# A third norm whose sums are gathered by adding DMAs and by VectorE instead of by TensorE

## The edit

Tile 0 keeps its path. From tile 1 on:

- GpSimd issues 32 DMAs a tile that copy or add each chunk of gelu's output (bf16, 128 x 512) from `g_sb` into one of two fp32 sums of 128 x 512, even chunks into `rs3_t` and odd ones into `rm3_t`. The first of each copies, the others add, and each waits for the one before it on the same sum. The first two wait until the projection of the tile before has been evacuated.
- ScalarE squares all 32 chunks, each one step after its gelu, into four slots of `gsq`. VectorE adds the squares into `sum_sq` (fp32), where it added the outputs before; it squares no chunk.
- VectorE scales a chunk when its DMA has landed and its square is made, instead of when its block of `stat3` is done.
- `stat3` on TensorE is left for tile 0 alone. After the feed VectorE adds the two sums, ScalarE rounds the sum of squares and the sum of outputs to bf16, VectorE makes their remainders, and TensorE gathers both sums over partitions with two matmuls each (`gather3`, in the place of `spread3`).
- Two semaphores of small loads at the start become one.

```diff
-    sum_g = qi[:, :].bitcast(F32)
+    sum_sq = qi[:, :].bitcast(F32)
...
     def gsq_at(k, h):
 
-        n, b = h % 4, "GRGSRGSG"[h // 4] if k else "G"
-        if b == "S":
-            return (stx, stq)[n // 2][:, n % 2 * T:n % 2 * T + T]
-        return ch(r3_b if b == "R" else gsq, n)
+        return ch(gsq, h % 4)
 
     def gsq_free(E, k, h):
 
             if q:
                 E.wait_ge(p_st3, q)
         elif q == 0:
-            E.wait_ge(p_st3, k * 8)
-        elif q == 1:
-            E.wait_ge(v_ev, k * ND)
-        elif q == 3:
-            if k + 1 < NSUP:
-                E.wait_ge(p_bc[1], k + 1)
-            else:
-                E.wait_ge(p_bc[2], k)
+            E.wait_ge(p_bc[3], k)
         else:
-            E.wait_ge(p_st3, k * 8 + (0, 0, 1, 0, 2, 3, 4, 6)[q])
+            E.wait_ge(v_ssq, (k - 1) * (NH - 1) + max(h - 4, 1))
 
 
     behind = lambda k: 6 if k else 0
-
-    ST3_AT = {6: (0,), 10: (1,), 18: (2, 3), 26: (4, 5)}
...
+        for k in range(1, NSUP):
+            for h in range(NH):
+                c, n = h % 2, (k - 1) * (NH // 2) + h // 2
+                E.wait_ge(a_gelu, k * NH + h + 1)
+                if h < 2:
+                    E.wait_ge(v_ev, k * ND)
+                    E.dma_start((rs3_t, rm3_t)[c], ch(g_sb, h)).then_inc(d_g[c], 16)
+                else:
+                    E.wait_ge(d_g[c], 16 * n)
+                    E.dma_start((rs3_t, rm3_t)[c], ch(g_sb, h), accum_op=ALU.add).then_inc(d_g[c], 16)
...
-        def stat3(k, b):
-            E.wait_ge(v_gs, 4 * b + 4 if k == 0 else NH + (k - 1) * NH // 2 + 2 * b + 2)
-            if k:
-                E.wait_ge(a_gs, (k - 1) * NH // 2 + 2 * b + 2)
+        def stat3(b):
+            E.wait_ge(v_gs, 4 * b + 4)
             if b == 0:
-                E.wait_ge(a_mb[2], k + 1)
-                E.wait_ge(v_var[2], k + 1)
-            if k:
-                for j in range(4):
-                    m = E.matmul(pS[32 * j:32 * j + 32, :], ones_bf[:, 0:32], gsq_at(k, 4 * b + j),
-                                 start=(b == 0), stop=(b == NH // 4 - 1))
-                m.then_inc(p_st3, 1)
-                return
...
-                if k:
-                    for b in ST3_AT.get(h, ()):
-                        stat3(k, b)
...
-        def spread3(k):
-            E.wait_ge(v_mix[3], k + 1)
+        def gather3(k):
+            E.wait_ge(a_mb[2], k + 1)
             E.wait_ge(v_var[2], k + 1)
             if k == 0:
+                E.wait_ge(v_mix[3], 1)
                 spread(3, rs3_t, pS, pQ)
                 return
-            E.matmul(pQ[:, :], ones_bf[:, :], ch(halves(rs3_t), 1), start=True, stop=True)
-            E.wait_ge(a_ghi, k)
-            E.matmul(pS[:, :], ones_bf[:, :], ch(g_parts, 0), start=True, stop=False)
-            E.wait_ge(v_glo, k)
-            E.matmul(pS[:, :], ones_bf[:, :], ch(g_parts, 1), start=False, stop=True).then_inc(p_bc[3], 1)
+            for n, b, parts in ((1, pQ, gsq), (2, pS, g_parts)):
+                E.wait_ge(a_ghi, 2 * k - 2 + n)
+                E.wait_ge(v_g, 3 * k - 2 + n)
+                for j in range(2):
+                    m = E.matmul(b[:, :], ones_bf[:, :], ch(parts, j), start=(j == 0), stop=(j == 1))
+            m.then_inc(p_bc[3], 1)
...
                 if e == 0:
-                    if k > 1:
-                        stat3(k - 1, NH // 4 - 2)
-                    stat3(k - 1, NH // 4 - 1)
+                    if k == 1:
+                        stat3(NH // 4 - 1)
                 elif e == 1:
-                    spread3(k - 1)
+                    gather3(k - 1)
...
-        y_part(k, 0, 0, 16)
-        stat3(k, NH // 4 - 2)
-        stat3(k, NH // 4 - 1)
-        y_part(k, 0, 16, NH)
-        spread3(k)
+        y_part(k, 0, 0, NH)
+        gather3(k)
...
+        def rounded_sq(k):
+            E.wait_ge(v_ssq, k * (NH - 1))
+            E.activation(ch(gsq, 0), sum_sq, AF.Copy).then_inc(a_ghi, 1)
+
         def rounded_g(k):
-            E.wait_ge(v_sg, k * (NH - 1))
-            E.wait_ge(p_st3, k * 8 + 5)
-            E.activation(ch(g_parts, 0), sum_g, AF.Copy).then_inc(a_ghi, 1)
+            E.wait_ge(v_g, 3 * k - 2)
+            E.activation(ch(g_parts, 0), rs3_t, AF.Copy).then_inc(a_ghi, 1)
+
+        def square3(k, h):
+            E.wait_ge(a_gelu, k * NH + h + 1)
+            gsq_free(E, k, h)
+            E.activation(gsq_at(k, h), ch(g_sb, h), AF.Square).then_inc(a_gs, 1)
...
-                if k and h % 2:
-                    E.wait_ge(a_gelu, k * NH + h + 1)
-                    gsq_free(E, k, h)
-                    E.activation(gsq_at(k, h), ch(g_sb, h), AF.Square).then_inc(a_gs, 1)
+                if k and h:
+                    square3(k, h - 1)
...
-                if e == 0:
-                    E.wait_ge(p_st3, k * 8)
-                    if k == 1:
-                        qa_fc_done(E, FC_PLACE.index("R0"))
-                    else:
-                        E.wait_ge(v_ev, (k - 1) * ND)
+                if e == 0 and k == 1:
+                    E.wait_ge(p_st3, 8)
+                    qa_fc_done(E, FC_PLACE.index("R0"))
                     sums_out(3, pS, rs3_t)
+                elif e == 0:
+                    rounded_g(k - 1)
...
             if k > 1:
-                rounded_g(k - 1)
+                rounded_sq(k - 1)
...
+        rounded_sq(NSUP - 1)
         rounded_g(NSUP - 1)
-        E.wait_ge(p_st3, NSUP * 8)
-        E.wait_ge(v_ev, (NSUP - 1) * ND)
-        sums_out(3, pS, rs3_t)
...
-        def add_g(k, h):
-
-            E.wait_ge(a_gelu, k * NH + h + 1)
+        def add_sq(k, h):
+
+            E.wait_ge(a_gs, (k - 1) * NH + h + 1)
             if h > 1:
-                E.wait_ge(v_sg, (k - 1) * (NH - 1) + h - 1)
+                E.wait_ge(v_ssq, (k - 1) * (NH - 1) + h - 1)
             elif k > 1:
-                E.wait_ge(a_ghi, k - 1)
-            E.tensor_tensor(sum_g, ch(g_sb, 0) if h == 1 else sum_g, ch(g_sb, h), ALU.add).then_inc(v_sg, 1)
-
-        def g_remainder(k):
-
-            E.wait_ge(a_ghi, k)
-            E.tensor_tensor(ch(g_parts, 1), sum_g, ch(g_parts, 0), ALU.subtract).then_inc(v_glo, 1)
+                E.wait_ge(a_ghi, 2 * k - 2)
+            E.tensor_tensor(sum_sq, gsq_at(k, 0) if h == 1 else sum_sq, gsq_at(k, h), ALU.add).then_inc(v_ssq, 1)
+
+        def sums_of_g(k):
+
+            for c in range(2):
+                E.wait_ge(d_g[c], 16 * k * (NH // 2))
+            E.tensor_tensor(rs3_t, rs3_t, rm3_t, ALU.add).then_inc(v_g, 1)
+            E.wait_ge(a_ghi, 2 * k - 1)
+            E.tensor_tensor(ch(gsq, 1), sum_sq, ch(gsq, 0), ALU.subtract).then_inc(v_g, 1)
+            E.wait_ge(a_ghi, 2 * k)
+            E.tensor_tensor(ch(g_parts, 1), rs3_t, ch(g_parts, 0), ALU.subtract).then_inc(v_g, 1)
 
         def gscale(k, h):
-            if h % 4 == 0:
-                E.wait_ge(p_st3, k * 8 + h // 4 + 1)
+            if k:
+                E.wait_ge(d_g[h % 2], 16 * ((k - 1) * (NH // 2) + h // 2 + 1))
+                E.wait_ge(a_gs, (k - 1) * NH + h + 1)
+            elif h % 4 == 0:
+                E.wait_ge(p_st3, h // 4 + 1)
             E.tensor_scalar_mul(ch(g_sb, h), ch(g_sb, h), lnw_pp[:, h:h + 1]).then_inc(v_sc, 1)
...
-                if k and h >= 2:
-                    add_g(k, h - 1)
-                if k == 0 or h % 2 == 0:
+                if k and h >= 3:
+                    add_sq(k, h - 2)
+                if k == 0:
                     gsquare(k, h)
                 if h >= 4 + behind(k):
                     gscale(k, h - 4 - behind(k))
...
             if k:
-                add_g(k, NH - 1)
+                add_sq(k, NH - 2)
+                add_sq(k, NH - 1)
...
-                    if k > 1:
-                        g_remainder(k - 1)
-                    mixed(3, k, pS, rs3_t)
+                    if k == 1:
+                        mixed(3, 1, pS, rs3_t)
+                    else:
+                        sums_of_g(k - 1)
```

More of the change, by code:

```diff
@@ L230, in build_nc @@
     d_x = [[sem(f"d_x{k}{c}") for c in range(ND)] for k in range(2)]
-    d_lam, d_lnw, d_lnb = sem("d_lam"), sem("d_lnw"), sem("d_lnb")
+    d_lam, d_ln = sem("d_lam"), sem("d_ln")
     d_wr = [sem(f"d_wr{e}") for e in range(ND)]
@@ L235, in build_nc @@
     d_re = {z: sem("d_r" + z) for z in dict.fromkeys(RELOAD.values())}
+    d_g = [sem("d_g0"), sem("d_g1")]
     d_y = [sem(f"d_y{d}") for d in range(ND)]
@@ L267, in build_nc @@
     v_q, v_qm, v_scan, v_x1 = sem("v_q"), sem("v_qm"), sem("v_scan"), sem("v_x1")
-    v_sg, v_glo, a_ghi = sem("v_sg"), sem("v_glo"), sem("a_ghi")
+    v_ssq, v_g, a_ghi = sem("v_ssq"), sem("v_g"), sem("a_ghi")
     v_gs, v_sc, v_ev0, v_ev = sem("v_gs"), sem("v_sc"), sem("v_ev0"), sem("v_ev")
@@ L349, in sync @@
         E.dma_start(lam_pp[:, :], LAM[:, :]).then_inc(d_lam, 16)
-        E.dma_start(lnw_pp[:, :], LNW[:, :]).then_inc(d_lnw, 16)
-        E.dma_start(lnb_pp[:, :], LNB[:, :]).then_inc(d_lnb, 16)
+        E.dma_start(lnw_pp[:, :], LNW[:, :]).then_inc(d_ln, 16)
```

(65 more changed lines are left out.)

## The computation

```python
# x: (16, 2048, 1024) fp32
def layernorm(x): return (x - mean(x)) / sqrt(var(x) + 1e-5)

# first half: a gated linear recurrence along the sequence
xn = layernorm(x)
r = sigmoid(xn @ W_r.T); i = sigmoid(xn @ W_i.T)
log_a = 8 * r * log_sigmoid(lambd)
a = exp(log_a); b = sqrt(max(1 - exp(2 * log_a), 0)) * (i * xn)
h[t] = a[t] * h[t-1] + b[t]
x = x + h

# second half: ternary weights, a norm over the 4096 hidden values
def absmean(W): g = mean(abs(W)) + 1e-6; return sign(W) * min(round(abs(W) / g), 1)
u = gelu(layernorm(x) @ absmean(W_fc).T)            # (.., 4096)
u = layernorm(u) * ln_w + ln_b                      # the third norm
x = x + u @ absmean(W_proj).T                       # (.., 1024)
```

## Where the time went without the edit

| | before |
|---|---|
| time, median of 3 runs | 1285.14 us (1284.07 to 1285.37) |
| profiled execution, its own time | 1285.12 us |
| span of its slowest core | 1283.6 us |
| TensorE busy (matmuls) | 1202.2 us, 94% |
| VectorE busy | 1018.9 us, 79% |
| ScalarE busy | 794.0 us, 62% |
| GpSimd busy | 27.6 us, 2% |

### Its profile

One profiled execution on the slowest core, in us unless ns is written; L12 is line 12 of the kernel. 1 busy time (PEld: TensorE's weight loads), 2 busy tenths in 40 slices (PEclk: granted clock), 3 DMA queues, 4 the chain that ended last, 5 costly groups with the idle time before them and its releaser, 6 DMA issues.

```text
span 1283.6 us, 19985 instructions; the slowest of 8 cores (1276.9 to 1283.6 us)
## 1 busy us (share of the span) xinstructions
PE 1202.2 (94%) x5831; PEld 523.9 (41%) x5831; DVE 1018.9 (79%) x1782; ACT 794.0 (62%) x1244; POOL 27.6 (2%) x44
## 2 busy tenths in 40 slices
PE   4837888999999999999999999999999999999998
PEld 1313233444444444444444444444444444444443
DVE  5888878779878988789878988789878988787643
ACT  5887879734687276854687276854687276843520
POOL 2000003100000000000000000000000000000000
PEclk8967999999999999999999999999999999999999
DMA  9966857511000200021000300021000300000001
GB/s 247 245 229 185 253 158 239 176 50 58 1 1 26 95 14 1 9 67 58 1 1 25 95 13 1 9 66 58 2 1 26 96 12 1 9 33 26 1 26 41
DMA packets 32794, 85.22 MB, mean 66 GB/s; under 512 B 4016, under 2 KB 4016, under 8 KB 32688
## 3 DMA queue, kind: packets, MB, share of 16 engines
q1 hardware_dynamic: 26928, 67.16, 16.7%
q0 software_dynamic: 5760, 16.78, 5.1%
HBM read 71.34 MB, written 16.78 MB: 69 GB/s over the span
## 4 chain that ended last, share of the span: by engine, by line
PE 76%; DVE 9%; ACT 6%; issue 5%; DMA 3%; DVEq 0%; ACTq 0%; POOL 0%; SPq 0%; POOLq 0%
PE gp L449 31%; PE yp L559 27%; PE gp L422 14%; DMA wp_f<-wp 1%; PE pS L498 1%; ACT gp L746 1%; DMA xb<-x 1%; DVE t_q L1088 1%; ACT t_a L753 1%; DVE mb_t L1027 1%; DVE tmp L1065 1%; DVE wp_f L1171 1%; DVE ln L1067 1%; DMA ln<-wp 1%; ACT gp L737 1%
## 5 line engine op out<-in xcount | busy, mean ns | idle before, releaser
L449 PE MATMUL gp<-ln,wfc_f 128*128 128x512 bf16 x2048 | 454.9, 382 | 3.3 <-DVE wfc_f L1171 3.3
L559 PE MATMUL yp<-g_f,wp_f 128*128 128x512 bf16 x2048 | 454.1, 380 | 2.0 <-DVE tmp L1136 2.0
L865 ACT ACTIVATE g_f<-gp 128x512 bf16<-128x512 f32 x256 | 150.3, 593 | 249.8 <-PE gp L449 242.2
L449 PEld LDWEIGHTS gp<-ln,wfc_f 128*128 128x128 fp8e4 x2048 | 198.9, 98 | 255.9 <-issue 25.1
L559 PEld LDWEIGHTS yp<-g_f,wp_f 128*128 128x128 fp8e4 x2048 | 200.0, 98 | 247.6 <-issue 10.6
L1121 DVE TENSOR_TENSOR qi<-qi,g_f 128x512 f32<-128x512 f32 x210 | 144.0, 686 | 26.5 <-ACT g_f L865 24.4
L422 PE MATMUL gp<-ln,wr_q 128*128 128x512 bf16 x504 | 123.1, 388 | 4.3 <-ACT t_a L753 3.8
L422 PE MATMUL gp<-ln,wi_q 128*128 128x512 bf16 x504 | 119.5, 380 | 5.2 <-DVE t_q L1079 2.8
L1131 DVE TENSOR_SCALAR g_f<-g_f,lnw_pp 128x512 bf16<-128x512 bf16 x256 | 84.1, 348 | 7.4 <-PE pS L498 7.3
L737 ACT ACTIVATE gp<-gp 128x1024 f32<-128x1024 f32 x64 | 64.4, 1006 | 39.7 <-PE gp L422 34.2
L1055 DVE TENSOR_TENSOR ln<-tmp,mb_t 128x512 bf16<-128x512 f32 x114 | 78.6, 689 | 6.8
(11 more groups left out here) (215 smaller groups left out, 1147.1 us busy)
## 6 DMA issues: line engine op xcount, KB each, us to landing
wp_f<-wp SPq DMA_DIRECT2D x32, 512.0 KB, 7.3
y<-xb SPq DMA_DIRECT2D x64, 256.0 KB, 2.1
xb<-x SPq DMA_DIRECT2D x48, 256.0 KB, 3.1
ln<-wp POOLq DMA_DIRECT2D x10, 512.0 KB, 5.2
wp_f<-wp POOLq DMA_DIRECT2D x9, 512.0 KB, 7.4
xb<-x SPq DMA_DIRECT2D x8, 512.0 KB, 6.9
wfc_f<-wfc SPq DMA_DIRECT2D x8, 512.0 KB, 25.0
g_f<-wfc SPq DMA_DIRECT2D x8, 512.0 KB, 19.0
```

What stands on the lines that cost most here:

```text
L449: m = E.matmul(bank(b), wfc_q[:, h * D + d * 128:h * D + (d + 1) * 128], ch(ln[k % 2], d), start=(d == 0), stop=(d == ND - 1))
L559: m = E.matmul(pY[b][:, :], wp_q[:, (d * NH + kh) * 128:(d * NH + kh + 1) * 128], ch(g_sb, kh), start=(kh == 0), stop=(kh == NH - 1))
L865: E.activation(ch(g_sb, h), bank(h % 4), AF.Gelu).then_inc(a_gelu, 1)
```

## Forecast, written ahead of the run

TensorE set the pace from tile 1 on; the change would make it wait at the gather for two lagging DMA chains. 1285 - 15 (matmuls removed) + 42 (wait) = 1312 us, range 1269 to 1375.

## Timing with the edit

The kernel now needs 2.9% more time.

The changed kernel takes 1322.12 us (median of 5 runs, 1321.07 to 1326.34) against 1285.14 us (5 runs, 1284.07 to 1286.67): a ratio of 1.0293, 95% interval 1.0281 to 1.0304. It is 37 us slower. Both dies show the same (median spans 1319.0 and 1316.1 us). Of the runs in the experiments two, in which the cores of one die showed a lower granted clock, are left out of the figures (1347.97 us with one hop less, 1433.74 us with the wait filled).

A forecast was written before the change was run, and what follows sets the result against it.

The forecast's parts named there:

- The removal of the statistics matmuls: TensorE's path, seven tiles: 2.3 us a tile removed, 16 us; with the gather's fourth matmul some 15 us remain.
- The wait: TensorE ahead of the gather: arrives 7 us after the feed, gather ready at 13; 6 us in 7 tiles, 42 us.
- The pace: Two DMA chains: 3.4 to 4.4 us a DMA, say 3.9, a pace of 1.95 us; last DMA lags 6.2 us.
- The condition for the other side: DMA chains: at 3.2 us or less a DMA they keep pace, no wait, 1270 us; chance of faster 0.31.
- ScalarE's squares: Feed: all 32 chunks squared, 0.59 + 0.63 us a step, under 1.75 us; tight early, with the next tile's input.
- VectorE's tail of adding and remainders: After the last DMA: adding sums, rounding, remainder and hand-offs, three passes like the squares' 0.63 us, about 2.3 us.

## Looking back

### Why the prediction was right in direction, and where its sum missed

The main cause of the 37 us: from tile 1 on, every tile adds its 32 chunks through two chains of DMAs in which each waits for the one before, and the chains do not keep pace with the feed, the matmuls that make the chunks. An undisturbed hop is 3.54 us (3.02 to land, 0.52 to the next issue), where TensorE makes the two chunks between in 3.46 us, so nothing that delays a chain is made good. In tile 5 the second chain's first DMA was issued at 903.8 us and its last at 962.59 us, 15 hops of 3.92 us on the mean with the disturbed ones. That last DMA was issued 7.7 us after its chunk was there (at 954.93 us); 1.5 us of this stood from the start, as the first DMA of a tile waits until the projection before it has been evacuated. TensorE then stood still for 6.3 us ahead of the matmuls that gather the sums over partitions (the gather). The run that spread the same DMAs over four sums shows the cause: the wait fell from 6.6 to 1.5 us a tile and the time from 1322 to 1278.5 us. Leaving out the last hop of each chain, and with it two chunks, gave back 27 us.

Point by point, the forecast being 1312 us (1285, less 15 for the matmuls removed, plus 42 for the wait), the measured time 1322 us:

- The removal of the statistics matmuls, put at 15 us with the gather's fourth matmul taken off, was worth 18 us. With plain copies in place of the adding DMAs, where each sum holds its last chunk alone and TensorE hardly waits, tile 1 takes 141.70 us from gather to gather (362.18 to 503.88 us), for 144.26 us before (364.39 to 508.65 us): 2.56 us less, in seven tiles 18 us. The gather itself grew from 0.65 to 1.35 us in this, so some 3.3 us a tile were removed. The matmuls' own rows hold 2.3 of them; where the rest lies was not traced.
- The wait, put at 42 us, was 39.7 us in tiles 1 to 6 and 3.1 us in the last (1.58, 0.91 and 0.61 us), 43 us. Its size was right in part by luck. The pace, put at 1.95 us a DMA, came out at 3.92/2 = 1.96 us in tile 5, but by two errors that offset each other: a DMA was taken to land in 3.9 us, and lands in 3.0; and the hop was taken to end with the landing, where another 0.5 us pass until the next is issued, and the disturbed hops add 0.4 us on the mean.
- The step that failed is the clock, which the sum did not have. After the wait TensorE's granted clock is 0.50, the lower of its two levels, 1.2 GHz. The gather took 1.72 us, for 1.35 us at full clock with plain copies or four sums (0.32 us of that is a wait for VectorE's last remainder). The 16 projection matmuls behind it (the half projection) took 3.94 to 5.36 us instead of 3.45, and in the last tile the rest of the projection 50.29 us instead of 48.51: 7 x 0.37 + 8.0 + 1.8 = 12 us. With it the sum closes: 1285 - 18 + 43 + 12 = 1322 us. Filling 5.2 us of each wait with matmuls kept the clock in three of six tiles, those in which at most 1.12 us of waiting was left ahead of the gather.
- The condition for the other side, that a DMA takes 3.2 us or less, was set on the wrong quantity. An undisturbed DMA did land in 3.0 us, and the kernel still was slower, as the chain's pace is landing plus the 0.5 us to the next issue. Where a hop fell well below the feed's pace, with plain copies that land in 2.3 us, the kernel took 1271.9 us, close to the 1270 us named for that side.
- ScalarE's squares, called tight early in the feed, and VectorE's tail of adding and remainders cost little: with plain copies the gather waits only 0.32 us for VectorE. The 1.14 us more ahead of the gather with four sums ended with VectorE's work too, in a run in which it does two more adds a tile, 0.69 and 0.68 us.

The Trainium skill, "DMA: Bandwidth & Descriptors", in "Anatomy of one DMA — SWDGE (gpsimd) path", fits a DMA from GpSimd's queue by 2.0 us and its bytes over 436 GB/s, which is an estimate of 2.6 us for 256 KB. The copies here landed in 2.3 us and the adding DMAs in 3.0: the first lies below the estimate and the second above it, and adding makes the difference.

The Trainium skill, "DMA: Bandwidth & Descriptors", in "Rules for kernel authors", says that an adding DMA reads its destination and writes it later with nothing to hold the bytes in between, and so asks to wait for the earlier one. By that, dropping the waits would lose chunks of the sum. No run here dropped them; what was run is more sums, where each chain has fewer DMAs in the same time.

What delays the disturbed hops stays open. Two of them in tile 5 landed in 4.10 and 4.84 us, at a time when no input was loaded and no output stored; the copies that open the chains, in tile 5 issued beside loads and stores, landed in 4.1 us (median of all tiles). The disturbed hops make up (3.92 - 3.54) x 15 = 5.7 us of the 7.7 us by which the last DMA of tile 5 came late, so more of the lag lies in them than in the undisturbed pace. Copies had such hops too (up to 4.2 us), and four sums did as well (5.2 us), at little cost, as those chains had time to spare.

### What to carry to other kernels

A chain of dependent DMAs runs at landing plus hand-off to the next issue, here 3.0 + 0.5 us for 256 KB added in SBUF; compare that sum, with a margin for disturbed hops, with the pace of the engine that feeds the chain. If it is near, as 3.54 us to 3.46 us was here, spread the same DMAs over more destinations before anything else: here twice the sums turned 2.9% slower into 0.5% faster. When a change makes TensorE wait some microseconds where it was solidly busy, look for a lower clock behind the wait and add it to the price; here it was 12 us beside 43 us of waiting.

### What the runs showed of the hardware that was not expected

A wait's length alone does not tell whether TensorE's clock falls. With the last hop of each chain left out, TensorE waited 2.17 us ahead of the gather of tile 3, and the clock stayed: the half projection behind it, and the stretch up to the gather with the wait in it (us, then busy time and count of PE, PEld, DVE, ACT and POOL, the granted clock, the DMA share, GB/s):

```profile
656.27:659.73 3.46, 3.46 (x18) 1.57 (x17) 0.69 (x1) 3.37 (x6) 0.00 (x0) 1.00 0.00 0
647.93:654.93 7.00, 4.83 (x24) 2.01 (x22) 4.70 (x13) 3.25 (x6) 1.72 (x2) 1.00 0.44 94
```

Shorter waits lowered it elsewhere: behind the 1.74 us of tile 5 in the run with the wait filled the half projection took 5.14 us. In the run with four sums the wait ahead of the gather is the same in tiles 1 to 6, 1.14 to 1.15 us; in five of them the half projection behind it takes 3.45 us, and in tile 4 the clock falls. There a second wait, inside the gather, was 0.68 us instead of 0.32 or 0.33, so the two together were still shorter than the 2.17 us above. The stretches of tile 4, the wait, the gather and the half projection, in the same columns:

```profile
791.10:792.26 1.16, 0.02 (x1) 0.03 (x1) 1.01 (x2) 0.65 (x2) 0.00 (x0) 1.00 0.00 0
792.26:794.23 1.97, 1.29 (x5) 0.37 (x5) 0.69 (x1) 1.73 (x3) 0.00 (x0) 0.86 0.01 4
794.23:799.10 4.87, 4.87 (x17) 1.91 (x16) 1.38 (x2) 4.37 (x8) 0.00 (x0) 0.71 0.01 3
```

This one tile cost 2 us more from gather to gather than its neighbours (144.94 for 142.83 to 143.24 us). Why the clock fell there and stayed up behind 2.17 us is open.

An adding DMA also holds GpSimd longer: the issue takes 0.86 us (median), for 0.53 us of a copy of the same shape.
